# The last block of a two-layer chunked attention kernel, in another order on all engines

**Trace summary.** How to read it: one execution, slowest core, us unless ns; L and a number is a source line. 1 busy time by engine, 2 the same in 40 slices (tenths; PEclk the granted TensorE clock), 3 DMA queues, 4 the chain that set the end, 5 groups by cost and what they waited for, 6 DMA issues and landing times.

```text
span 2060.2 us, 103914 instructions
## 1 busy us (share of the span) xinstructions
PE 2007.0 (97%) x44544; PEld 1730.3 (84%) x44544; DVE 1563.2 (76%) x1997; ACT 1363.1 (66%) x1855; POOL 1450.7 (70%) x745
## 2 busy tenths in 40 slices
PE   6899999999999999999999999999999999999994
PEld 5788888888888888888888888888888888888883
DVE  4667877877877877777777778778778778778776
ACT  4556666666676676676676666666666666666765
POOL 4566677777677777777777777777767777776764
PEclk9999999999999999999999999999999999999997
DMA  4233333343332442343343333333333334333423
GB/s 116 66 97 87 84 97 97 105 117 92 109 117 86 111 121 84 109 123 86 107 117 94 107 113 98 107 108 93 117 98 103 117 93 108 117 87 112 119 72 129
DMA packets 246424, 212.21 MB, mean 103 GB/s; under 512 B 48768, under 2 KB 180352, under 8 KB 246400
## 3 DMA queue, kind: packets, MB, share of 16 engines
q1 hardware_dynamic: 246400, 211.88, 35.5%
HBM read 111.16 MB, written 33.55 MB: 70 GB/s over the span
## 4 chain that ended last, share of the span: by engine, by line
PE 96%; DVE 1%; issue 1%; POOL 1%; ACT 0%; DMA 0%; ACTq 0%; SPq 0%; POOLq 0%; DVEq 0%
PE proj L286 36%; PE scores L286 35%; PE scores L350 10%; PE att L391 9%; PE att L369 4%; PE proj L369 3%; DMA res<-w_in_t_dram 0%; DVE soft L631 0%; POOL soft L823 0%; POOL res L840 0%; POOL soft L817 0%; DVE top L639 0%; DVE stats L669 0%; DVE o_lo L618 0%; DVE total L643 0%
## 5 line engine op out<-in xcount | busy, mean ns | idle before, releaser
L817 POOL TENSOR_TENSOR soft<-soft,top 128x1024 f32<-128x1024 f32 x256 | 495.2, 1934 | 400.3 <-DVE top L639 400.3
L823 POOL TENSOR_TENSOR soft<-soft,inv_total 128x1024 f32<-128x1024 f32 x256 | 488.3, 1907 | 134.8 <-DVE inv_total L647 134.6
L631 DVE TENSOR_TENSOR soft<-scores,key_neg 128x1024 f32<-128x1024 f32 x256 | 312.2, 1219 | 160.8 <-PE scores L350 155.2
L643 DVE TENSOR_REDUCE total<-soft 128x16 f32<-128x1024 f32 x256 | 312.3, 1220 | 57.0 <-ACT soft L488 43.3
L286 PE MATMUL proj<-ctx_hi,w_in_lo 128*128 128x512 f32 x1024 | 336.7, 410 | 10.7 <-DVE w_in_lo L729 10.7
L484 ACT ACTIVATE softT<-att 128x1024 f32<-128x1024 f32 x128 | 131.2, 1025 | 300.5 <-PE att L369 300.5
L286 PE MATMUL proj<-ctx_lo,w_in_hi 128*128 128x512 f32 x1024 | 322.4, 396 | 1.2 <-issue 1.2
L286 PE MATMUL proj<-ctx_hi,w_in_hi 128*128 128x512 f32 x1024 | 323.1, 397 | 0.0
L639 DVE TENSOR_REDUCE top<-soft 128x16 f32<-128x1024 f32 x256 | 312.4, 1220 | 8.8
L499 ACT ACTIVATE o_hi<-att,bias_in 128x512 fp32r<-128x512 f32 x254 | 161.0, 685 | 207.7 <-PE att L391 207.7
L488 ACT ACTIVATE soft<-soft 128x1024 f32<-128x1024 f32 x256 | 269.9, 1054 | 21.5 <-POOL soft L817 20.9
(11 more groups left out here) (56 smaller groups left out, 3443.6 us busy)
## 6 DMA issues: line engine op xcount, KB each, us to landing
v<-v_new SPq DMA_DIRECT2D x512, 128.0 KB, 2.4
ctx_raw<-ctx_dram SPq DMA_DIRECT2D x64, 512.0 KB, 5.7
mask<-mask_dram SPq DMA_DIRECT2D x128, 256.0 KB, 3.4
x_raw<-x_dram SPq DMA_DIRECT2D x64, 512.0 KB, 4.4
out_dram<-res SPq DMA_DIRECT2D x64, 512.0 KB, 2.7
key_mask<-mask_dram SPq DMA_DIRECT2D x128, 64.0 KB, 3.0
res<-w_in_t_dram SPq DMA_DIRECT2D x2, 768.0 KB, 6.2
res<-w_out_t_dram SPq DMA_DIRECT2D x2, 256.0 KB, 5.3
```

Of the source, the lines that this page charges most:

```text
L631: nc.vector.tensor_tensor(soft[l][:, hf].rearrange("p r c g k -> p r (c g k)"), scores[:, :, hf * cols:(hf + 1) * cols], key_neg[:, hf].re ...
L643: nc.vector.reduce_sum(total[:, l, hf, :], per_softmax(soft[l][:, hf]), AX.X).then_inc(totalled, 1)
L817: nc.gpsimd.tensor_tensor(per_softmax(soft[l][:, hf]), per_softmax(soft[l][:, hf]), top[:, l, hf, :].unsqueeze(2).to_broadcast([P, SOFTMAX ...
L823: nc.gpsimd.tensor_tensor(per_softmax(soft[l][:, hf]), per_softmax(soft[l][:, hf]), inv_total[:, l, hf, :].unsqueeze(2).to_broadcast([P, S ...
```

**Starting point.**

| what | value |
|---|---|
| median of three runs | 2062.45 us |
| the profiled execution's own time | 2062.28 us |
| its span in the trace | 2060.2 us |
| TensorE matmul busy | 2007.0 us, 97% |
| VectorE busy | 1563.2 us, 76% |
| GpSimd busy | 1450.7 us, 70% |
| ScalarE busy | 1363.1 us, 66% |

**Reference program.**

```python
# x, ctx: (16, 256, 2048); 8 heads of 32 channels; chunks of 64 positions
def layer(x, ctx, mask, W_in, b_in, W_out, b_out):
    q, k, v = split(ctx.T @ W_in.T + b_in)             # per position
    s = einsum('bnqhd,bnkhd->bnhqk', q, k) / sqrt(32)   # within a chunk
    s = s + where(mask > 0, 0, -1e9)
    o = einsum('bnhqk,bnkhd->bnqhd', softmax(s), v)
    out = (o @ W_out.T + b_out).T * mask + x
    mu, var = mean(out, axis=2), variance(out, axis=2)  # over 2048 positions
    return (out - mu) * rsqrt(var + 1e-5)
y = layer(layer(x, ctx, mask, *L0), ctx, mask, *L1)
```

**Modification.** TensorE makes the scores of unit 127 right after its projections, and the output of unit 124 two steps later, into the `proj` banks. The output of unit 126 goes behind the transposes of unit 127. The output of the last unit takes its products with the low part last. The attended values of unit 125, not of 126, go to the context buffers. ScalarE, VectorE and GpSimd follow with their work in a fitting order. The x of the last block is loaded into `ctx_raw`. Layer 1 of the last-but-one sequence is aggregated before layer 0 of the last one. The residual addition of block 62 goes from GpSimd to VectorE, where that of block 63 already was.

```diff
 # TensorE
-            i = BLOCKS - 1
-            pe_unit(i, 0)
-            for hf in range(HALVES):
-                transposes(UNITS - 2, 0, hf)
-            score(UNITS - 1)
-            for u in (UNITS - 3, UNITS - 2):
-                attend(u, u % 2)
-            for u in (UNITS - 3, UNITS - 2):
-                for m in range(KT):
-                    fill_out(u, u % 2, m)
-            for hf in range(HALVES):
-                transposes(UNITS - 1, 1, hf)
-            attend(UNITS - 1, 1)
-            for m in range(KT):
-                fill_out(UNITS - 1, 1, m)
+            u = UNITS - 1
+            for hf in range(HALVES):
+                transposes(u - 2, 1, hf)
+            score(u - 1)
+            attend(u - 3, 0)
+            for m in range(KT):
+                for bank in range(2):
+                    fill_qk(u, 1, m, bank)
+            for half in range(HALVES):
+                fill_v(u, 1, half)
+            score(u)
+            for hf in range(HALVES):
+                transposes(u - 1, 0, hf)
+            attend(u - 2, 1)
+            for m in range(KT):
+                fill_out(u - 3, 0, m)
+            attend(u - 1, 0)
+            for m in range(KT):
+                fill_out(u - 2, 1, m)
+            for hf in range(HALVES):
+                transposes(u, 1, hf)
+            for m in range(KT):
+                fill_out(u - 1, 0, m)
+            attend(u, 1)
+            for m in range(KT):
+                fill_out(u, 1, m)
...
 # fill_out of the last unit
+                    pe.wait_ge(o_hi_stored, 2 * u + 2)
+                    for j, (w, o) in enumerate(products[:KT] + products[2 * KT:] + products[KT:2 * KT]):
+                        if j >= 2 * KT:
+                            pe.wait_ge(o_lo_stored, 2 * u + 1 + j - 2 * KT)
+                        mm = nc.tensor.matmul(out_bank(u, m), w, o, start=(j == 0), stop=(j == 3 * KT - 1))
...
 # VectorE, the end
             take_out(0, last)
...
-            nc.vector.tensor_tensor(res[:, last % RES_RING], masked_out[:], x_raw[:], ALU.add).then_inc(last_x_added, 1)
+            nc.vector.tensor_tensor(res[:, last % RES_RING], masked_out[:], ctx_raw[:], ALU.add).then_inc(last_x_added, 1)
+            for g in range(KT):
+                store_o_lo(u, 1, g)
             dve.wait_ge(last_x_added, 1)
             statistics(0, last, NB - 1)
-            aggregate(n, [0], 2 * BLOCKS + 2 * (BLOCKS - 2 - LAG))
-            dve.wait_ge(res1_added, last - LAG)
-            statistics(1, last - 1 - LAG, NB - 2)
-            for g in range(KT):
-                store_o_lo(u, 1, g)
-            normalise(0, last, n, last_norm0_done)
-            dve.wait_ge(res1_added, last - LAG + 1)
-            statistics(1, last - LAG, NB - 1)
-            aggregate(n + 1, [1], 2 * BLOCKS + 2 * (BLOCKS - LAG))
+            aggregate(n + 1, [0], 2 * BLOCKS + 2 * (BLOCKS - LAG))
 
             take_out(1, last)
+            normalise(0, last, n + 1, last_norm0_done)
...
-            for b in range(NB - 1):
-                if b == 1:
-                    dve.wait_ge(last_res1_added, 1)
-                    statistics(1, last, NB - 1)
+            dve.wait_ge(last_res1_added, 1)
+            statistics(1, last, NB - 1)
+            dve.wait_ge(norm0_done, last)
+            nc.vector.tensor_tensor(res[:, (last - 1) % RES_RING], res[:, (last - 1) % RES_RING],
+                                    att1[:, (last - 1) % ATT_RING], ALU.add).then_inc(last_res1_added, 1)
+            for b in range(NB - 2):
                 dve.wait_ge(res1_added, BLOCKS - NB + b + 1)
                 statistics(1, BLOCKS - NB + b, b)
+            dve.wait_ge(last_res1_added, 2)
+            statistics(1, last - 1, NB - 2)
             aggregate(n + 2, [1], 4 * BLOCKS)
...
 # GpSimd, after the divisions of unit 127
-            for i in range(BLOCKS - NB, BLOCKS - 1):
+            for i in range(BLOCKS - NB, BLOCKS - NB // 2):
                 add_residual(i)
```

More of the change, by code:

```diff
@@ L159, in build_attention @@
         stats_done, aggregated, var_ready = sem("stats_done"), sem("aggregated"), sem("var_ready")
+        last_slot_stored = sem("last_slot_stored")
         last_x_added, last_norm0_done = sem("last_x_added"), sem("last_norm0_done")
@@ L176, in attended @@
         def attended(u):
-            return (ctx_hi, ctx_lo) if isinstance(u, int) and u == UNITS - 2 else (o_hi, o_lo)
+            return (ctx_hi, ctx_lo) if isinstance(u, int) and u == UNITS - 3 else (o_hi, o_lo)
         def out_bank(u, m):
+            if isinstance(u, int) and u == UNITS - 4:
+                return proj[:, m, :]
             return scores[:, m if isinstance(u, int) and u == UNITS - 2 else 2 + m, :]
@@ L207, in load_mask, with store_out @@
                 sp.dma_start(mask_bc[l][:], at(mask_rows, i).partition_broadcast(P)).then_inc(mask_loaded[l], 16)
-            def store_out(i, done, count):
+            def store_out(i, done, count, stored=out_stored):
                 sp.wait_ge(done, count)
-                sp.dma_start(at(out_blocks, i), res[:, i % RES_RING]).then_inc(out_stored, 16)
+                sp.dma_start(at(out_blocks, i), res[:, i % RES_RING]).then_inc(stored, 16)
             def move_values(u, l):
@@ L268, in _ @@
                 sp_block(r, norm1=True)
-            for r in range(BLOCKS - 3, BLOCKS):
-                sp_block(r, norm1=True)
+            sp_block(BLOCKS - 3, norm1=True)
+            r = BLOCKS - 2
+            move_values(2 * r + 1, 1)
+            sp.wait_ge(x_added, r)
+            sp.dma_start(x_raw[:], at(x_blocks, r)).then_inc(x_loaded, 16)
+            move_values(2 * r + 2, 0)
+            sp.wait_ge(ctx_lo_ready, BLOCKS)
+            sp.dma_start(ctx_raw[:], at(x_blocks, r + 1)).then_inc(x_loaded, 16)
+            sp.wait_ge(w_taken, TAKEN + 4 * r)
+            load_mask(1, r + 1)
+            store_out(r - RES_RING, norm1_done, r - RES_RING + 1)
+            move_values(2 * r + 3, 1)
+            store_out(r + 1 - RES_RING, norm1_done, r - RES_RING + 2, last_slot_stored)
             NB = BLOCKS_PER_BATCH
@@ L278, in _ @@
                 store_out(BLOCKS - NB + b, norm1_done, BLOCKS - NB + b + 1)
-            sp.wait_ge(out_stored, 16 * BLOCKS)
+            sp.wait_ge(out_stored, 16 * (BLOCKS - 1))
+            sp.wait_ge(last_slot_stored, 16)
         @block.tensor
@@ L321, in fill_out @@
             def fill_out(u, l, m):
-                if exists(u + 1, UNITS):
+                if isinstance(u, int) and u == UNITS - 4:
+                    pe.wait_ge(softT_stored, 2 * u + 6)
+                elif exists(u + 1, UNITS):
                     pe.wait_ge(masked, 2 * u + 6 if exists(u + 2, UNITS) else 2 * UNITS)
                 else:
-                    pe.wait_ge(w_taken, TAKEN + 2 * u - 1 + m)
-                pe.wait_ge(o_lo_stored, 2 * u + 2)
+                    pe.wait_ge(w_taken, TAKEN + 2 * u - 3 + m)
                 hi, lo = attended(u)
[L331 to L334, removed]
+                products = [(w[:, k, m * P:(m + 1) * P], o[:, k, :]) for w, o in
+                            ((w_out_lo[l], hi), (w_out_hi[l], lo), (w_out_hi[l], hi)) for k in range(KT)]
+                if exists(u + 1, UNITS):
+                    pe.wait_ge(o_lo_stored, 2 * u + 2)
+                    passes(out_bank(u, m), products, w_filled)
+                else:
+                    pe.wait_ge(o_hi_stored, 2 * u + 2)
[3 more added lines that the diff above has]
+                        mm = nc.tensor.matmul(out_bank(u, m), w, o, start=(j == 0), stop=(j == 3 * KT - 1))
+                    mm.then_inc(w_filled, 1)
             def score(u):
@@ L340, in score @@
                 pe.wait_ge(v_stored, 2 * u + 2)
-                reached(pe, w_taken, TAKEN + 2 * u - 4)
+                reached(pe, w_taken, TAKEN + 2 * u - (4 if exists(u + 1, UNITS) else 6))
                 pe.sem_inc(pe_waited)
@@ L355, in transposes @@
                 pe.wait_ge(divided, 2 * u + hf + 1)
+                if hf == 0 and isinstance(u, int) and u >= UNITS - 2:
+                    pe.wait_ge(o_lo_stored, 2 * u - 2 if exists(u + 1, UNITS) else 2 * u)
                 if hf == 1 and exists(u + 1, UNITS):
@@ L361, in transposes @@
                 elif hf == 1:
-                    pe.wait_ge(softT_stored, 2 * u)
+                    pe.wait_ge(w_taken, TAKEN + 2 * u - 4)
                 pe.sem_inc(pe_waited)
@@ L492, in store_o_hi @@
                 hi, _ = attended(u)
-                if hi is o_hi:
+                if hi is not o_hi:
+                    act.wait_ge(v_filled, 2 * UNITS)
+                elif isinstance(u, int) and u == UNITS - 2:
+                    act.wait_ge(w_filled, 2 * u - 2)
+                else:
                     reached(act, w_filled, 2 * u)
-                else:
-                    act.wait_ge(v_filled, 2 * UNITS)
                 for g in range(KT):
@@ L571, in _ @@
             i, u = BLOCKS - 1, UNITS - 1
-            act_unit(i, 0, n, norm0=True, norm1=True)
```

(107 more changed lines are left out.)

**Forecast.** The prediction took the tail to be bound by one dependency chain through unit 127, from scores to final normalisation. Its terms, 7.5 - 1.2 + 1 - 2 = 5.3 us off, gave 2057.2 us, range 2053.5 to 2061.5.

**After the run.** The kernel needs nearly the same time, 0.13% less.

The changed kernel takes 2059.14 us (median of 22 runs, 2055.61 to 2061.73), the kernel before 2061.97 us beside it. The ratio is 0.9987, 95% interval 0.9981 to 0.9993: 2.8 us or 0.13% less, between 1.4 and 3.9 us. The gain is small, but clear of its interval.

The account below looks back on a forecast made before the run.

Parts of the forecast that it names:

- One chain through unit 127: Tail from about 2005 us to 2060.2 us: one dependency chain from unit 127's scores to the final normalisation bounds the kernel.
- Scores 3.2 us earlier: Unit 127's scores, begun at 2009.79 us though its values were stored at 2006.56, follow the values about 3.2 us earlier.
- Transposes of unit 127 7.5 us earlier: Unit 127's transposes, begun at 2030.23 us behind the outputs of 125 and 126, start an estimated 7.5 us earlier.
- the issue gaps: On TensorE, gaps like the 2.31 us one; the slower case counted one more of 2.3 us.
- roughly half of the 7.82 us: Unit 126's output, about half of the 7.82 us block of outputs before unit 127's transposes, moves behind those transposes.
- 1.2 us given back by the output of unit 126: Now ahead of unit 127's attention, this output takes back about 1.2 us, mostly hidden behind copies of the transposed weights.
- 1 us returned by the high parts first: At the last output, starting on the high parts returns about 1 us.
- 2 us lost behind the last output: Additions of blocks 62 and 63 and normalisation of 63 on VectorE cost about 2 us; GpSimd's additions no longer end last.
- The way to the other side: TensorE: 2.3 us more on each of three outputs plus another gap, ending about 2066.5 us; chance of slower 0.06.

**Why the prediction was right in its direction and too large in its size.**

It forecast 5.3 us less (2057.2 us, range 2053.5 to 2061.5), with chances of 0.62 for faster and 0.32 for the same. Measured were 2.8 us (1.4 to 3.9), or 0.13%, clear of its interval but too small to be counted as faster: the direction and the range held, the likeliest outcome did not, and the gain was about half of the forecast.

**Main cause.** The reorder made the output of unit 127, layer 1 of the last block, available 4.36 us earlier, but the end does not hang on unit 127. It hangs on another chain: VectorE's in-order queue, the aggregate (mean and variance) of layer 0 of the last sequence, two residual additions on GpSimd, the last statistics. That aggregate came 2.30 us later than before, counted from the common start of the block. The additions, which had waited for a later aggregate before, so began only 1.44 us earlier, and the end moved by 1.79 us in the traces. With the products of units 126 and 127 cut so that the last output was ready another 4 us earlier, the kernel took 2059.36 us, no less than without the cut. With 3.96 us of VectorE's work ahead of that aggregate left out as well, it took 2056.68 us, and the stretch behind unit 126's attention fell by 3.11 us.

**One chain through unit 127: wrong already for the kernel before.** There, too, GpSimd's additions ended last: VectorE, after the addition and statistics that followed unit 127's output, idled 0.98 us for the third of them. These additions do not read unit 127's output. They stood in GpSimd's queue behind the scale of the second aggregate (ready at 2041.07 us), and that aggregate in VectorE's queue. The chain of waits passes through the output all the same, as the first half of it was taken at nearly the same time (2041.02 us). The prediction's sum counts along unit 127 alone. Along that path the terms came out as 4.45 - 1.52 + 1.43 - 2.57 = 1.79 us, against 7.5 - 1.2 + 1 - 2 = 5.3 us.

**Scores 3.2 us earlier: right.** They began 3.07 us earlier.

**Transposes of unit 127 7.5 us earlier: too large.** It was 4.45 us. The attention of unit 126 ended about where it had, at 31.5 instead of 31.1 us: the same products have to be made by then, the issue gaps came again (1.82 us in the transposes of 126, 2.15 us in the attention of 125), and the output of unit 124 ran at a mean granted clock of 0.63, 4.53 us for 12 matmuls where unit 125's took 3.05 us at 1.00 (2018.89 to 2021.94). What was won lies between the attention of 126 and the transposes of 127: one output less, and that of 125 took 3.05 us instead of 4.88 us at a clock of 0.54. The output moved away, taken for roughly half of the 7.82 us, was 2.96 us of them. The low clock in the output of 124 was not the loss it looks like, though: with that output cut to 4 matmuls, the attention of 126 ended no sooner after that of 125 (7.18 against 6.85 us), as TensorE waited instead.

**1.2 us given back by the output of unit 126, 1 us returned by the high parts first: about right, the second partly by luck.** From the transposes of 127 to its attention it is 4.31 us instead of 2.79 us, 1.5 us given back. From the start of its attention to the taken output it is 8.12 us instead of 9.55 us, 1.4 us returned. Of these, 1.3 us are the earlier start of the output (2.93 instead of 4.24 us after the attention's). The output itself was 0.7 us shorter (3.83 instead of 4.52 us), at a granted clock of 1.00 where it had been 0.51 for the first 3.3 us, which the prediction did not count; and VectorE, busy elsewhere, finished taking it 0.6 us later after the last product.

**2 us lost behind the last output: near in size by luck, wrong in its reason.** From the taken output to the end it is 20.20 us instead of 17.63 us, 2.57 us more. The prediction put this on the additions moved to VectorE and said that GpSimd's additions no longer end last. They still did: two of them stand in the chain with 6.46 us. With block 62's addition put back on GpSimd alone, the stretch behind unit 126's attention took 35.64 instead of 35.52 us, so this part of the change cost and brought nothing in the new order; the time, 2059.24 us beside 2060.6 us for the kernel before on that chip, does not tell it apart. In the old order, done alone, it made the kernel slower, 2063.08 us or a ratio of 1.0012, with 1.0 us more behind the taken output. What the prediction left out is VectorE's queue. The new queue puts the taking of unit 124's output (1.40 us), the statistics of layer 1 of block 59 (1.28 us) and the aggregate of that layer ahead of the last layer-0 output, and the low part of unit 127 (1.40 us) ahead of layer 0's aggregate. VectorE ran 91% busy from unit 126's attention to that aggregate, against 71% before, and could make up little.

**The way to the other side**, more issue gaps and low clock on all three outputs, came only in part: the output of 124 was slow, those of 125, 126 and 127 ran at full clock.

One more loss lay in the order of the last statistics: those of block 62, ready on VectorE, waited behind those of block 61, which waited for GpSimd. With the two exchanged, the stretch behind unit 126's attention fell by 1.09 us. The change in the median, 2059.14 to 2058.68 us, is too small beside the spread of the runs to be told by the times alone.

**What to carry to other kernels.**

When work is brought forward at the end of a kernel, draw every chain that ends there, not only the one through the last unit: here the unit brought forward was 4.4 us earlier, and another chain, made longer by the new order, kept all but 1.8 us. Read an in-order engine's queue as a chain of its own, and ask what stands in it ahead of a step that many things wait for (the aggregate of a whole layer): leaving out 3.96 us there, with the last products cut as well, gave 2.7 us. Moving that work behind the aggregate instead was not tried here. For effects of a few microseconds in 2000, lay the traces on each other at the first changed instruction, as 3.9 of the 5.7 us between these two spans lay ahead of it.

**What the runs showed of the hardware.**

A residual addition of 128 x 1024 float32 values on GpSimd took 2.33 us beside VectorE's statistics, which read one tensor, and 3.15 to 3.3 us where an addition of VectorE, which reads two, fell into it. VectorE's own addition took 1.23 us when it began ahead of GpSimd's, and 1.47, 1.73, 1.78 and 1.98 us when it began inside one. Each time the addition that began later was lengthened by most of what was left of the other. In the kernel before, 0.69 us of GpSimd's first addition was left when VectorE's began, and VectorE's took 0.55 us longer; in the changed kernel GpSimd's began with 0.95 us of VectorE's left and took 0.82 us longer (start, duration, engine; before, then after):

```profile
2041.02 2.37 POOL L840 TENSOR_TENSOR res<-res,att 128x1024 f32<-128x1024 f32 x1
...
2042.70 1.78 DVE L793 TENSOR_TENSOR res<-res,att 128x1024 f32<-128x1024 f32 x1
```

```profile
2035.39 1.23 DVE L882 TENSOR_TENSOR res<-res,att 128x1024 f32<-128x1024 f32 x1 [0.17 <-DVE res L738]
2035.67 3.15 POOL L933 TENSOR_TENSOR res<-res,att 128x1024 f32<-128x1024 f32 x1 [1.63 <-ACT res L555]
```

So two such additions run nearly one after the other, and moving one to the other engine while both add brought nothing in the new order and cost 1.0 us in the old.

The Trainium skill, SBUF — State Buffer, section "Who interferes with whom", says that a VectorE instruction with two SBUF inputs contends with a GpSimd instruction that reads SBUF, and that the port pair the two share is an exclusive lock. The traces agree: additions contend and statistics do not, and the later addition waits for most of the earlier one's rest. The Trainium skill, Perfetto Trace Analysis, section "Optimizing Scalar/DVE Operations", says that offloading between these two engines might not help, as they share an SBUF read port. The two moves of that addition agree, 0.1 us one way and 1.0 us the other.
